# A tile's 32-row shift moved from TensorE and ScalarE to two SBUF transfers, and zero products on TensorE in the drains

**Profiler page.** The page is one execution under the profiler, slowest core; times in us unless marked ns, Lnnn a source line. Parts: engine busy times, 40 slices in busy tenths (PEclk is TensorE's granted clock), DMA queues, the critical chain, the costliest instruction groups (busy, mean ns, idle before and its releaser), DMA issues. The chain is left out here.

```text
span 3388.0 us, 103004 instructions
## 1 busy us (share of the span) xinstructions
PE 3218.7 (95%) x42016; PEld 2199.1 (65%) x42016; DVE 2962.3 (87%) x5370; ACT 2528.7 (75%) x4368; POOL 2538.7 (75%) x1365
## 2 busy tenths in 40 slices
PE   6999999999999999997997899999999999999997
PEld 3666666666666666664564566666666666666665
DVE  7989999899999899994677899899999999999995
ACT  4777777777877777873586777777787778777873
POOL 7888888888888788880003988788888888888881
PEclk9999999999999999998798999999999999999998
DMA  2110010010010000001000000000000000000000
GB/s 82 50 31 2 21 31 2 21 31 2 21 31 2 21 18 2 2 14 37 1 2 33 2 2 2 33 2 2 33 2 2 33 2 2 34 2 2 2 2 14
DMA packets 31050, 53.30 MB, mean 16 GB/s; under 512 B 11510, under 2 KB 24054, under 8 KB 27254
## 3 DMA queue, kind: packets, MB, share of 16 engines
q1 hardware_dynamic: 30582, 46.71, 4.2%
HBM read 37.26 MB, written 9.44 MB: 14 GB/s over the span
## 5 line engine op out<-in xcount | busy, mean ns | idle before, releaser
L447 POOL TENSOR_TENSOR arena<-arena 128x1024 f32<-128x1024 f32 x384 | 722.8, 1903 | 395.7 <-DVE arena L552 395.7
L440 POOL TENSOR_TENSOR arena<-arena 128x1024 f32<-128x1024 f32 x384 | 906.8, 2361 | 30.6 <-DVE arena L562 0.5
L431 POOL TENSOR_TENSOR arena<-arena 128x1024 f32<-128x1024 f32 x384 | 767.1, 1998 | 51.3 <-ACT arena L808 38.1
L1053 PE MATMUL ps_a<-w_qk,stream 128*128 128x512 f32 x1536 | 757.0, 616 | 13.1 <-DVE arena L562 11.7
L1068 PE MATMUL ps_h<-arena,w_vo 128*128 128x256 f32 x3072 | 730.7, 381 | 11.9 <-DVE arena L552 6.1
L808 ACT ACTIVATE arena<-ps_a 128x512 f32<-128x512 f32 x768 | 418.9, 602 | 315.0 <-PE ps_a L1053 305.6
L1068 PEld LDWEIGHTS ps_h<-arena,w_vo 128*128 128x128 f32 x3072 | 562.9, 191 | 86.0 <-issue 7.7
L562 DVE TENSOR_TENSOR arena<-ps_a,arena 128x1024 f32<-128x1024 f32 x384 | 467.1, 1216 | 50.1 <-ACT arena L808 49.5
L568 DVE TENSOR_REDUCE arena<-arena 128x16 f32<-128x1024 f32 x384 | 462.8, 1205 | 36.1 <-ACT arena L814 36.0
L1046 PE MATMUL ps_t<-ident,arena 128*128 128x128 f32 x3072 | 402.0, 274 | 29.8 <-ACT arena L819 21.2
L814 ACT ACTIVATE arena<-arena 128x1024 f32<-128x1024 f32 x384 | 413.4, 1077 | 8.7 <-ACT arena L808 0.4
(11 more groups left out here) (163 smaller groups left out, 5011.2 us busy)
## 6 DMA issues: line engine op xcount, KB each, us to landing
w_qk<-fWqkv SPq DMA_DIRECT2D x12, 1024.0 KB, 5.3
vo_scr<-w_vo SPq DMA_DIRECT2D x6, 1024.0 KB, 5.6
w_vo<-vo_scr SPq DMA_DIRECT2D x6, 1024.0 KB, 7.3
arena<-fWqkv SPq DMA_DIRECT2D x6, 512.0 KB, 7.7
arena<-fWo SPq DMA_DIRECT2D x6, 512.0 KB, 8.3
w<-fW SPq DMA_DIRECT2D x12, 192.0 KB, 5.6
w<-fW SPq DMA_DIRECT2D x6, 341.0 KB, 3.2
w_scr<-w SPq DMA_DIRECT2D x6, 341.0 KB, 7.1
```

Source lines behind the costliest of these rows:

```text
L431: pool.tensor_tensor(swapped.rearrange("p (c d) -> p c d", d=DH), raw[n].rearrange("p (c d) -> p c d", d=DH), tab.unsqueeze(1).to_broadcas ...
L440: pool.tensor_tensor(r, r, swapped, ALU.add).then_inc(add_s, 1)
L447: pool.tensor_tensor(r, r, rn[u % 2][:, n * HEADS:(n + 1) * HEADS].unsqueeze(2) .to_broadcast([P, HEADS, DH]), ALU.mult).then_inc(rot_s, 1)
L1053: last = pe.matmul(A[:, n * 512:(n + 1) * 512], stream[:, c0:c0 + P], w_qk[:, u // TILES % 2, off:off + 512], start=True, stop=True)
```

**Timings so far.**

- median of 3 runs: 3391.22 us (3385.19 to 3392.05)
- the profiled execution, its own time: 3389.85 us
- its span in the trace: 3388.0 us (1.85 us lie around it)
- first stack, steps and drain: about 20 to 1592 us
- global attention and its projections: about 1592 to 1832 us
- second stack: about 1832 to 3388 us
- busy: TensorE, VectorE, ScalarE, GpSimd: 95%, 87%, 75%, 75%
- mean granted clock of TensorE: 0.98 of 2.4 GHz

**Reference program.**

```python
def stack(x):                                  # DEPTH = 6, 16 heads of 64
    for i in range(DEPTH):
        x = attn_layer(shift_tokens(x), ...) + x   # windows of 32 queries, keys of own and previous window
        x = ffn_layer(shift_tokens(x), ...) + x    # layer norm, 128 -> 2 x 341, a * gelu(gate), -> 128
x = x + 0.5 * stack(layernorm(x))
x = x + global_attention(layernorm(x))         # 4 heads of 32, masked by a learned distance
x = x + 0.5 * stack(layernorm(x))
```

**Patch.**

1. One transpose of the tile (k=1) is left on TensorE, and ScalarE copies 128x128 instead of 128x256, into `x_win[u % 3][:, 1, :]`. `x_win[..][:, 0, :]` is filled by two transfers that SyncE issues, 96 rows out of the same tile and 32 rows out of the tile before. `means` waits for them (`shifted`), two steps later; ScalarE waits for those of unit u-2 before it overwrites a tile. SyncE's program for each stack becomes a loop over steps, in which the loads and stores of weights sit at fixed units (5, and t = 8 and t = 14 of each layer), behind that unit's transfers.
2. `zero_blocks` clears `x_win` too: 3328 columns.
3. `turn_over(bank, n)`: n products of a zero tile `spare`, 128x128 two-byte weights against 512 columns, into a PSUM bank that nobody reads. They are put into the drain of both stacks, around `post(0, 3)`, and between the projections and the scores of the global attention.

```diff
+            def shift_rows(st):
+                u = st.unit(0)
+                here, above = x_win[u % 3], x_win[(u - 1) % 3]
+                sp.wait_ge(xw_sb, st.tiles(u))
+                wait(sp, mean_ps, st.tiles(u - 3))
+                sp.dma_start(here[WIN:P, 0, :], here[0:P - WIN, 1, :]).then_inc(shifted[u % 3], 16)
+                sp.dma_start(here[0:WIN, 0, :], above[P - WIN:P, 1, :]).then_inc(shifted[u % 3], 16)
...
+            def first_stack(st):
+                u = st.unit(0)
+                shift_rows(st)
+                if u == 5:
+                    store_folded(0)
...
+                layer, t = u // TILES + 1, u % TILES
+                if layer < DEPTH and layer >= 2 and t == 8:
+                    sp.wait_ge(y2_ps, (layer - 1) * TILES // 2)
+                    sp.wait_ge(fold_out[layer % 2], 32 * (layer // 2))
+                    load_w1(layer)
+                    load_qk(layer)
+                if layer < DEPTH and t == 14:
+                    store_folded(layer)
...
+            def second_stack(st):
+                shift_rows(st)
+                if 2 <= layer < DEPTH and t == 8:
+                    sp.wait_ge(y2_ps, DUOS + (layer - 1) * TILES // 2)
+                    load_qk(layer)
+                    load_folded(layer)
...
 # ScalarE, stage 0
                     wait(act, mean_ps, st.tiles(u - 3))
-                    act.activation(x_win[u % 3].rearrange("p k d -> p (k d)"), S[:, 512:512 + 2 * D], ACT.Copy)\
-                       .then_inc(xw_sb, 1)
+                    wait(act, shifted[(u + 1) % 3], 32 * shifts(st.block, u - 2))
+                    if u == 0:
+                        act.wait_ge(zero_done, st.block + 1)
+                    act.activation(x_win[u % 3][:, 1, :], S[:, 512:512 + D], ACT.Copy).then_inc(xw_sb, 1)
 # TensorE
+            def turn_over(bank, n):
+                for _ in range(n):
+                    pe.matmul(bank, spare[:], spare[:].unsqueeze(1).to_broadcast([P, 4, P]), start=True, stop=True)
...
+                drained = st.s > UNITS + 1
+                if drained and even:
+                    pe.wait_ge(prob_done, (st.block + 1) * UNITS)
+                    turn_over(S[:, 0:512], 5)
                 if even and st.duo_on(8):
                     hidden(st.duo(8), 2)
+                if drained and not even:
+                    turn_over(S[:, 0:512], 4 if st.s == UNITS + 3 else 12)
...
+                if drained and even and st.duo_on(6):
+                    turn_over(S[:, 0:512], 4)
                 if even and st.duo_on(6):                       # the centring product L1149
...
+                    if st.s == UNITS + 5:
+                        turn_over(S[:, 0:512], 2)
                     hidden(st.duo(7), 0)
...
-                    for k in range(2):
-                        last = pe.transpose(S[:, 512 + k * D:512 + (k + 1) * D],
-                                            stream[:, c0 - WIN + k * WIN:c0 - WIN + k * WIN + P], ident[:])
-                    last.then_inc(xw_ps, 1)
+                    pe.transpose(S[:, 512:512 + D], stream[:, c0:c0 + P], ident[:]).then_inc(xw_ps, 1)
                 if st.s == UNITS + 5:
                     post(st.block, 2)
+                if st.s == UNITS + 5:
+                    turn_over(S[:, 0:512], 4)
...
                     pe.wait_ge(xw_sb, st.tiles(v))
+                    pe.wait_ge(shifted[v % 3], 32 * shifts(st.block, v))
...
             steps(0, body)
+            turn_over(S[:, 0:512], 6)
             post(0, 3)
+            turn_over(H[0][:], 18)
...
             for g in range(4):
+                if g == 2:
+                    turn_over(H[1][:], 8)
                 values(g)
+            turn_over(H[1][:], 6)
```

More of the change, by code:

```diff
@@ L91, in folded_at, with shifts @@
     return (layer, phase) if layer < DEPTH and 0 <= phase < 4 else None
+def shifts(block, u):
+    return block * (UNITS // 3) + u // 3 + 1 if u >= 0 else 0
 def duo_col(d):
@@ L128, in build @@
         stream = sb("stream", [P, PAD + L + 2])
+        spare = sb("spare", [P, P], BF16)
         rope = sb("rope", [P, TILES, 4 * DH])
@@ L160, in build @@
         k_t = [carve(PAIRS * (WIN + P)).rearrange("p (c t) -> p c t", c=PAIRS) for _ in range(2)]
+        x_win = [carve(2 * D).rearrange("p (k d) -> p k d", k=2) for _ in range(3)]
         zeroed = used[0]
-        x_win = [carve(2 * D).rearrange("p (k d) -> p k d", k=2) for _ in range(3)]
         stage0 = used[0]
@@ L266, in build @@
             sem, "const_in gain_in late_in id_in x_in w0_in w1_in w_in g_win zero_done misc_done cast_done out_done".split())
+        shifted = [sem(f"shifted{n}") for n in range(3)]
+        spare_done = sem("spare_done")
         start_lo, start_hi = map(sem, "start_lo start_hi".split())
@@ L363, in _, with store_folded @@
             load_w2(0, late_in)
-            for layer in range(DEPTH):
-                if layer >= 1:
-                    sp.wait_ge(vo_ps, 2 * layer)
-                    load_fold(layer)
-                    if layer >= 2:
-                        sp.wait_ge(y2_ps, (layer - 1) * TILES // 2)
-                        sp.wait_ge(fold_out[layer % 2], 32 * (layer // 2))
-                    load_w1(layer)
-                    load_qk(layer)
+            def shift_rows(st):
[5 more added lines that the diff above has]
+                sp.dma_start(here[0:WIN, 0, :], above[P - WIN:P, 1, :]).then_inc(shifted[u % 3], 16)
+            def store_folded(layer):
                 sp.wait_ge(vo_sb, 2 * layer + 2)
@@ L377, in _ @@
                 sp.dma_start(w1_scr[layer], w_1[:, layer % 2, :]).then_inc(fold_out[layer % 2], 16)
+            def first_stack(st):
+                if not st.on(0):
+                    return
+                u = st.unit(0)
+                shift_rows(st)
+                if u == 5:
+                    store_folded(0)
+                    sp.wait_ge(vo_ps, 2)
+                    load_fold(1)
+                    load_w1(1)
+                    load_qk(1)
+                layer, t = u // TILES + 1, u % TILES
[6 more added lines that the diff above has]
+                    store_folded(layer)
+                    if layer + 1 < DEPTH:
+                        sp.wait_ge(vo_ps, 2 * layer + 2)
+                        load_fold(layer + 1)
+            def second_stack(st):
+                if not st.on(0):
+                    return
+                u = st.unit(0)
+                shift_rows(st)
+                layer, t = u // TILES + 1, u % TILES
+                if 2 <= layer < DEPTH and t == 8:
+                    sp.wait_ge(y2_ps, DUOS + (layer - 1) * TILES // 2)
+                    load_qk(layer)
+                    load_folded(layer)
+            steps(0, first_stack)
             for n in range(2):
@@ L393, in _ @@
             load_folded(1)
-            for layer in range(2, DEPTH):
-                sp.wait_ge(y2_ps, DUOS + (layer - 1) * TILES // 2)
-                load_qk(layer)
-                load_folded(layer)
+            steps(1, second_stack)
             for g in range(4):
@@ L662, in fold_gain @@
                                   ALU.mult).then_inc(w1g_done, 1)
+            dve.memset(spare[:], 0.0).then_inc(spare_done, 1)
             dve.memset(stream[:, 0:PAD], 0.0)
@@ L1228, in _ @@
             pe.wait_ge(id_in, 16)
+            pe.wait_ge(spare_done, 1)
             for g in range(4):
```

**Forecast.** TensorE was taken to bound the kernel, arriving last at `means` in even steps. Terms -10.6 + 0.7 - 4.4 - 2.9 + 0.4 = -16.8 us against 3389.85 gave 3373 us, range 3360 to 3385.

**Outcome.** Faster: a run takes 0.79% less time than it did.

The median of the changed kernel is 3364.22 us over four runs, against 3388.32 us of the kernel before beside it (3385.19 to 3392.05). The ratio is 0.9921, with a 95% interval of 0.9901 to 0.9942: 0.8% faster, where 0.5% was forecast (3373, range 3360 to 3385). The profiled execution took 3362.7 us, its span 3360.9; before it was 3388.0.

The account below looks back on a forecast made before the run.

Parts of the forecast that it names:

- The transpose, -10.6: Even steps, ahead of `means`: one transpose less on TensorE saves 0.11 us in each of 96 steps, -10.6 us.
- Rival B: In the steps, VectorE takes TensorE's place and they win nothing; only the drains count: 3384 us, chance 0.15.
- The transfers, 0: Two per unit, issued some 31 us before `means` needs them, landing in about 2.6 us: cost 0.
- ScalarE's copy, 0: The copy of the tile halves, but ScalarE then waits for `means` anyway: 0 us.
- The memset, +0.7: Start of the second stack: the larger GpSimd memset takes 0.67 us longer and pushes VectorE along, +0.7 us.
- What a zero product takes, 0.21: Each zero product of 512 columns takes 0.21 us at the upper clock level, double at the lower.
- The second drain, -4.4: Drain of the second stack: zero products cost 1.7 us and give back 5.5 and 0.6 from clock falls, -4.4 us.
- the first, -2.9: Drain of the first stack: zero products cost 1.7 and 0.6 us, shorter products and following work give more back, -2.9 us.
- the first fall: TensorE's clock fall behind the drain's first long wait, 3.06 us; costs 1.7 us, one chance in three to go, -0.6.
- The attention, +0.4: Attention's beginning: zero products outlast their waits, +0.4 us, and the clock falls to 0.50 all the same.
- Rival A: The clock holds in the attention too, 6.4 to 13 us less: 3360 to 3367 us, chance 0.15.
- Rival C: New transfers hold up TensorE's instructions at the scores by d per step, price 192 d: slower, chance 0.08.

Follow-up runs that it names:

- the run of the even steps: Changed kernel with the second, shifted transpose put back in the even steps only, into columns nobody reads: 3374.64 us, ratio 0.9957.
- before with 32 products: Kernel before with 32 small f32 products added ahead of its first transposes, moving TensorE's instruction positions by 128: 3386.35 us, ratio 0.9990.

**Why the prediction came out as it did.**

**The transpose, -10.6: right.** Pair 30.63 to 30.52, in the even steps alone; put back there it costs 3374.64 - 3362.70 = 11.9 us, put back in the odd steps nothing. Rival B, that VectorE takes TensorE's place, falls: TensorE is still the last to arrive in the even step.

**The transfers, 0: right.** They land 1.9 and 1.8 us after issue, against more than 25 us of cover, and without them the time is no less. The bound taken from transfers of 0.1 KB, 2.6 us, was above the price of 48 KB. **ScalarE's copy, 0:** right for the usual step pair, which takes 30.63 us with both transposes in the even step, whether the copy is halved (the run of the even steps) or not (before); what it does elsewhere no run separates.

**The memset, +0.7: neither shown nor refuted.** It takes 2.87 us for 2.23, but the stretch from the attention's last scores to the second stack's first projection, 15.1 us before and 16.1 after, is also 16.0 in a kernel with the old memset (before with 32 products).

**What a zero product takes, 0.21: right.** Twelve take 2.75 us, five 1.25, their tails included.

**The second drain, -4.4, and the first, -2.9: right.** (In the first, the parts named, 3.0, 0.2 and 0.2, make 3.4 and not the 3.6 of the sum.) Over all profiles, the last stretch is 49.5 us in the mean of five without zero products and 45.9 in nine with them (45.0 where the first fall is gone too, 46.6 where not), so -3.7; the first drain 75.4 and 72.1, -3.3. The run of the zero products alone gave -6.9 in time, forecast -4.4 - 2.9 + 0.4 = -6.9. The chance of one in three for the first fall to go was too low for the two drains: it went in eleven of sixteen.

**The attention, +0.4: right that the fall stays,** and where it was expected. Its length is less plain. The clock stood at its lower level for 17.1 us in each of the eight profiles that have the change's zero products and no more of them there, and for 20.5 us three times and 34.1 twice in the five that have none. The attention took 191.5 us in seven of the eight and 192.7 in one; of the five, 191.5 us in two, 192.6 in one and 197.7 in the two with 34.1. So most of the 6.2 us between the two profiles is luck of the profile before. Whether the zero products save 2 or 3 us here in the mean, as a part of their 6.9, is not shown. Rival A, that the clock doesn't fall at all, is refuted. Its lower price, 6.4 us, is near what the fall still costs, 5.2.

**Instruction supply: the term that the sum put at nothing.** Rival C had it as a danger, d more per step through the transfers; that didn't come: the idle time of the scores for issue is 15.7 us in the changed kernel, and 23.2 before (the group of the kernel before):

```profile
L1222 PE MATMUL ps_s<-arena 64*32 64x64 f32 x24576 | 292.9, 226 | 23.2 <-issue 23.2
```

But I counted the stalls at loads "as noise of 4 us". They come back at the same steps where positions and loads are the same, and they are larger. In the profiled pair the stacks gave 19.0 us, 10.6 by the transpose and 8.4 by the rest, of which 11.4 in the pairs with units 69 and 117 (6.17 and 5.49 before, 0.23 and -0.01 after), with 3.0 given back in others. That is the profiled pair. By medians: 3388.3 - 6.9 - 10.6 = 3370.8 from the measured parts, and 3362.7 measured, 8.1 less, and for these 8.1 us the cause is open. The long stalls alone don't give them: the run with only SyncE's order had neither at units 69 and 117, and its median was that of the kernel before. Positions moved by 128 gave 3 to 6 us with the same work. Against positions as the whole cause stands that all nine kernels with the single transpose or with one put back in half of the steps came out 3 to 14 us under the sum of their parts, whatever their positions, while the two with both transposes everywhere and another part of the change (3379.60, 3385.94) met theirs. What all nine share, and no run takes out, is ScalarE's halved copy and the larger memset.

**The sum.** -16.8 us were forecast and -25.6 measured. 3373 for 3362.7 lies within the range, because the parts that I could read from rows came out within about a microsecond, and the range had room for the 8 us that no term of the sum had.

**What to carry to other kernels.**

Ask of each product which engine arrives last where it is awaited: the same transpose is worth 0.11 us in one step and nothing in the next. Short zero products in waits keep TensorE's clock up when they are placed in the stretch where it falls and cost nothing where a wait covers them. And before a difference of 0.1 or 0.2% is read as the effect of an edit, add instructions that do nothing and see how far the time moves by that alone; a single profile of a kernel can stand 11 us from its median.

**What was not expected of the hardware.**

- TensorE's instructions come 256 at a time, 16 KB. A dense burst (256 instructions in 1.27 us) that meets such a boundary between its 218th and its 253rd instruction pays 0.9 us in the median, and 2.5 to 3.8 us when three or four loads of weights were issued 2.4 to 1.1 us before it (4.9 us once, behind stores and loads); bursts with such gaps were 21 to 34 of 192 in each kernel. Gaps of 2.0 to 2.5 us also came where no load had been issued within 6 us before.
- Adding 128 instructions that do nothing made a kernel of 3389 us 2.7 us faster (ratio 0.9990, 0.9981 to 0.9999), although they took time themselves; adding 256 moved it by their own time and nothing else that can be told.
- 64 products of f32 with 16 columns, their weights loaded anew each time, took 27.49 us at the start, 0.43 us each, as much as the prediction has for an f32 product of 512 columns at the upper clock; each is recorded as four instructions.
- A transfer of 48 KB within the on-chip memory landed in 1.9 us, sooner than one of 0.1 KB in 2.6 us.
